# One tail rearranged: normalisation and additions moved between engines, and constant products in TensorE's waits

**Profile.** The page is one execution under the profiler, slowest core; times in us unless marked ns, Lnnn a source line. Parts: engine busy times, 40 slices in busy tenths (PEclk is TensorE's granted clock), DMA queues, the critical chain, the costliest instruction groups (busy, mean ns, idle before and its releaser), DMA issues.

```text
span 576.0 us, 10033 instructions
## 1 busy us (share of the span) xinstructions
PE 470.9 (82%) x2704; PEld 423.7 (74%) x2705; DVE 406.0 (70%) x675; ACT 197.6 (34%) x475; POOL 232.0 (40%) x259
## 2 busy tenths in 40 slices
PE   0667767259999999999999999999999945297574
PEld 0666656159999999999999999999999933285442
DVE  4798899757777777777777777777777617838634
ACT  0145674313333333333333233323333206024254
POOL 0414735223444443443344334434443259925330
PEclk9997886769999999999999999999999986587779
DMA  8507700467777666555655666666665435000003
GB/s 220 171 0 165 167 2 2 118 168 215 207 205 207 200 194 203 199 198 194 200 199 199 199 199 199 199 199 199 200 198 170 120 121 215 1 1 0 0 1 110
DMA packets 58256, 85.89 MB, mean 149 GB/s; under 512 B 8388, under 2 KB 49476, under 8 KB 58006
## 3 DMA queue, kind: packets, MB, share of 16 engines
q1 hardware_dynamic: 49540, 50.29, 29.3%
q0 software_dynamic: 7952, 35.23, 20.0%
q10 hardware_dynamic: 738, 0.05, 0.1%
HBM read 42.84 MB, written 10.13 MB: 92 GB/s over the span
## 4 chain that ended last, share of the span: by engine, by line
PE 68%; DVE 20%; DMA 4%; issue 2%; POOL 2%; ACT 2%; SPq 1%; DVEq 0%; POOLq 0%
PE ps L848 62%; PE ps L975 4%; DVE arena L1320 3%; DMA k_early<-in_const 2%; DVE hood L1241 2%; DVE arena L1222 1%; DVE tile_e L1337 1%; DMA hood<-hood 1%; PE ps L910 1%; DVE stats L1195 1%; DVE arena L1327 1%; DVE tvar L1254 1%; PE ps L1162 1%; DMA hood<-hoods,src_idx 1%; DVE tail L1494 1%
## 5 line engine op out<-in xcount | busy, mean ns | idle before, releaser
L848 PE MATMUL ps<-wt_parts,hood_parts 128*128 x852 | 186.7, 355 | 15.6 <-DVE hood_parts L1423 15.6
L848 PEld LDWEIGHTS ps<-wt_parts,hood_parts 128*128 128x128 f32 x852 | 144.7, 191 | 16.7 <-issue 16.1
L571 POOL DMA_INDIRECT mixed<-loop_sb,dst_idx x71 | 70.1, 987 | 176.2 <-DVE loop_sb L1413 172.2
L1407 DVE STREAM_TRANSPOSE ps<-hood 128x896 f32<-128x896 f32 x71 | 130.5, 1838 | 13.7 <-DMA hood<-hood 8.6
L732 ACT ACTIVATE loop_sb<-ps 128x384 f32<-128x384 f32 x71 | 34.9, 491 | 223.6 <-PE ps L848 223.6
L1417 DVE COPY loop_sb<-ps 128x384 f32<-128x384 f32 x71 | 39.6, 558 | 67.5 <-PE ps L975 67.3
L848 PE MATMUL ps<-wt_high,hood_parts 128*128 x284 | 73.3, 339 | 0.0
L848 PEld LDWEIGHTS ps<-w_sb,loop_sb 128*128 128x128 f32 x426 | 58.5, 191 | 19.6 <-issue 1.0
L566 POOL DMA_INDIRECT hood<-hoods,src_idx x48 | 47.7, 994 | 35.7 <-DMA hood<-hood 16.6
L848 PE MATMUL ps<-w_sb,loop_sb 128*128 x426 | 57.2, 270 | 0.7 <-DVE loop_sb L1417 0.7
L848 PE MATMUL ps<-wt_whole,loop_sb 128*128 x142 | 57.3, 484 | 0.0
(11 more groups left out here) (241 smaller groups left out, 653.8 us busy)
## 6 DMA issues: line engine op xcount, KB each, us to landing
hood<-hood SPq DMA_DIRECT2D x192, 112.0 KB
hood<-loop_sb SPq DMA_DIRECT2D x92, 112.0 KB
hoods<-turn SPq DMA_DIRECT2D x4, 1164.0 KB, 17.0
tail<-mixed SPq DMA_DIRECT2D x8, 384.0 KB, 6.1
arena<-in_x SPq DMA_DIRECT2D x4, 384.0 KB, 6.9
w_sb<-in_w SPq DMA_DIRECT2D x1, 1152.0 KB, 15.0
hood<-in_x SPq DMA_DIRECT2D x1, 1152.0 KB, 7.0
out<-hood SPq DMA_DIRECT2D x6, 192.0 KB, 2.1
```

The costliest lines, as they stand in the source:

```text
L571: pool.indirect_dma_start(mixed[:, :], bass.IndirectOffsetOnAxis(ap=dst_idx[:, t:t + 1], axis=0), res[:, t % RING, :], None).then_inc(scat ...
L848: return pe.matmul(o, lhsT, rhs, start=first, stop=last, **more)
L1407: dve.transpose(turned.rearrange("p (k i t) -> p t k i", k=KC, t=QUART), quarters_sb[s % TURN].rearrange("p (t j k) -> p t k j", t=QUART, ...
```

**Timings so far.**

| what | value |
|---|---|
| time, median of 3 runs | 575.84 us (575.12 to 581.09) |
| profiled execution: its own time / its span | 577.94 us / 576.0 us |
| TensorE busy / VectorE / ScalarE / GpSimd | 82% / 70% / 34% / 40% of the span |
| mean granted TensorE clock | 0.915 |
| chain that ended last: TensorE / VectorE / ScalarE | 68% / 20% / 2% of the span |

**Task.**

```python
# layer 0: two of eight experts for each position, weighted
eo = stack([expert(x, ...) for e in range(8)]);  y = (wk * gathered).sum(axis=1)
# the layers stand in a residual block with a group norm ahead of each (in the kernel: group_norm(0), group_norm(1))
# layer 1, on the normalised input
x1 = c1x1(x, conv1_w); x_0, x_05, x_1 = split(x1)
Fre = frft2d(x_05, 0.5); mag, pha = abs(Fre), angle(Fre)
mag_out = c1x1(c3x3(mag * mask1) * mask1 + c1x1(mag * mask2) * mask2); pha_out = c1x1(pha)
ifrft = abs(frft2d(mag_out * exp(1j * pha_out), -0.5))
fre = rfft2(x_1); mo, po = c1x1(abs(fre)), c1x1(angle(fre)); x_1o = irfft2(mo * exp(1j * po))
out = c1x1(concat([c1x1(x_0), ifrft, x_1o]))
```

**Patch.** Five things are changed in the tail. In the second group norm VectorE normalises half of the blocks (images 0 and 1) and ScalarE the other half (images 2 and 3), by a scale and a shift. The copy of u out of PSUM is made in two halves. The linear path's bias and addition become one operation of VectorE on PSUM for each group, four of them after the theta addition and four after yc; ScalarE's copies and GpSimd's additions of this path go. The products of the Fourier part (into bank 6) come ahead of those of the phase (into bank 5), and one linear product moves behind a wait. At six places TensorE multiplies an identity with 384 columns of constants, 4 to 12 times, into a bank that nobody reads at that time (`keep_warm`). The declarations are left out of the diff.

```diff
@@ -414,6 +415,7 @@
         WHOLE_DVE = 2
         SPLIT_FIRST, SPLIT_LATE = 3, E - 2
         BANDS_EARLY = 2
+        LIN_EARLY = 4
         HOT_POOL = 3
 
         def by_pool(s):
@@ -638,11 +640,6 @@
             pool.tensor_tensor(mout, mp[:, 0:FCH, 0, :], cst(MASK_OUT).unsqueeze(1).to_broadcast([128, FCH, P]),
                                ALU.mult).then_inc(masked, 1)
 
-            for g in range(NG):
-                pool.wait_ge(lin_copied, g + 1)
-                at = slice(g * 512, (g + 1) * 512)
-                pool.tensor_tensor(residual(g * 512, 512), residual(g * 512, 512), lin[:, at], ALU.add).then_inc(lin_added, 1)
-
 
         @block.scalar
         def _(act):
@@ -767,9 +764,20 @@
             act.activation(fold2[:, :], ps[0:C, 6, 0:C], ACT.Copy)
             act.activation(bias2[:, :], ps[0:C, 6, C:C + 1], ACT.Copy).then_inc(small_copied, 1)
 
-            act.wait_ge(u_ready, 1)
-            act.activation(u.rearrange("p c w -> p w c"), ps[:, :, :].rearrange("p n (w c) -> p (n w) c", c=128)[:, :, 0:2 * CH],
-                           ACT.Copy).then_inc(u_copied, 1)
+            act.wait_ge(shift_ready, 1)
+            for q in range(GL):
+                at = slice(q * W // GL, (q + 1) * W // GL)
+                for b in range(B // 2, B):
+                    last = act.activation(columns(gn)[:, at, b * H:(b + 1) * H],
+                                          columns(residual(q * TOK // GL, TOK // GL))[:, :, b * H:(b + 1) * H],
+                                          ACT.Identity, scale=grstd[:, 1, b:b + 1], bias=tail_shift[:, b:b + 1])
+                last.then_inc(gn_shared, 1)
+            for h in range(2):
+                at = slice(h * W // 2, (h + 1) * W // 2)
+                act.wait_ge(u_ready, h + 1)
+                act.activation(u[:, :, at].rearrange("p c w -> p w c"),
+                               ps[:, 4 * h:4 * h + 4, :].rearrange("p n (w c) -> p (n w) c", c=128)[:, :, 0:2 * CH],
+                               ACT.Copy).then_inc(u_copied, 1)
 
             for h in range(2):
                 act.wait_ge(t1_ready, h + 1)
@@ -783,16 +791,10 @@
                 act.activation(re[:, 2 * h:2 * h + 2, :], v[:, :, 0, :], ACT.Copy)
                 act.activation(im[:, 2 * h:2 * h + 2, :], v[:, :, 1, :], ACT.Copy).then_inc(z_copied, 1)
 
-            def linear(g):
-                act.wait_ge(lin_ready, g + 1)
-                act.activation(lin[:, g * 512:(g + 1) * 512], ps[0:C, LIN_BANK[g], :], ACT.Identity, bias=bias2[:, 0:1]).then_inc(lin_copied, 1)
-
             act.wait_ge(mag2_ready, 1)
             act.activation(mp[:, :, 0, :], mag2, ACT.Sqrt).then_inc(mag_ready, 1)
             act.wait_ge(ratio_ready, 1)
             act.activation(e1, e3, ACT.Arctan).then_inc(atan_ready, 1)
-            for g in range(4):
-                linear(g)
 
             act.wait_ge(rmix_ready, 1)
             for k in range(FCH):
@@ -800,8 +802,6 @@
                 act.activation(theta[:, FCH + k, :], ps[:, 6, (2 * k + 1) * P:(2 * k + 2) * P], ACT.Identity, bias=b)
                 last = act.activation(amp[:, FCH + k, :], ps[:, 6, 2 * k * P:(2 * k + 1) * P], ACT.Identity, bias=b)
             last.then_inc(rmix_copied, 1)
-            for g in range(4, 6):
-                linear(g)
             act.wait_ge(angle_ready, 1)
             act.wait_ge(filled, 4)
             act.activation(sin_t, theta, ACT.Sin).then_inc(trig_ready, 1)
@@ -812,8 +812,6 @@
                 last = act.activation(amp[:, k, :], ps[:, 7, k * P:(k + 1) * P], ACT.Identity,
                                       bias=small_sb[:, k, S_B_MAG:S_B_MAG + 1])
             last.then_inc(amp_ready, 1)
-            for g in range(6, NG):
-                linear(g)
 
             act.wait_ge(r_ready, 1)
             v = ps[:, 1, :].rearrange("p (k s r) -> p s k r", k=FCH, s=2)
@@ -1046,6 +1044,11 @@
 
 
 
+            def keep_warm(bank, n):
+                for _ in range(n):
+                    mm(ps[:, bank, 0:3 * 128], ident, k_sb[:, :])
+
+            keep_warm(5, 12)
             for g in range(NG):
                 pe.wait_ge(y_ready, g + 1)
                 if g >= 4:
@@ -1061,7 +1064,9 @@
             mm(ps[0:C, 6, 0:C], fold1[:, :], c2a_sb[:, :])
             mm(ps[0:C, 6, C:C + 1], c2a_sb[:, :], b0_sb[:, :]).then_inc(small_ready, 1)
 
+            keep_warm(5, 8)
             group_norm(1)
+            keep_warm(5, 4)
 
 
             pe.wait_ge(c1_padded, 1)
@@ -1069,11 +1074,14 @@
             for w in range(W):
                 if w % (W // GL) == 0:
                     pe.wait_ge(gn_ready, GL + w * GL // W + 1)
+                    pe.wait_ge(gn_shared, w * GL // W + 1)
+                half_no, at = divmod(w, W // 2)
                 last = mm(ps[:, w // 4, w % 4 * 128:(w % 4 + 1) * 128], columns(gn)[:, w, :], c1_sb[:, CH:])
-            last.then_inc(u_ready, 1)
+                if at == W // 2 - 1:
+                    last.then_inc(u_ready, 1)
 
             pe.wait_ge(ld["spectral"], 16)
-            pe.wait_ge(u_copied, 1)
+            pe.wait_ge(u_copied, 2)
             for k in range(NCH):
                 last = mm(ps[:, 1 + k // 2, (k % 2) * 2 * P:(k % 2 + 1) * 2 * P],
                           u[:, k * C4:(k + 1) * C4, :].rearrange("p c w -> p (c w)"), cst(F_RE if k < FCH else W_RE, 2))
@@ -1092,7 +1100,7 @@
 
             def linear(g):
                 if g == 5:
-                    pe.wait_ge(lin_copied, 3)
+                    pe.wait_ge(lin_added, 3)
                 mm(ps[0:C, LIN_BANK[g], :], fold2, gn[:, g * 512:(g + 1) * 512]).then_inc(lin_ready, 1)
 
             pe.wait_ge(z_copied, 2)
@@ -1103,6 +1111,7 @@
                 return kmix[:, m * FCH + k, o * C4:(o + 1) * C4, :].rearrange("p c w -> p (c w)")
 
 
+            keep_warm(7, 4)
             pe.wait_ge(kron_ready, 4 * FCH + 2)
             pe.wait_ge(masked, 1)
             for o in range(FCH):
@@ -1117,24 +1126,26 @@
             pe.wait_ge(pha_ready, 1)
             for o in range(FCH):
                 for k in range(FCH):
-                    last = mm(ps[:, 5, o * P:(o + 1) * P], mix_chunk(2, k, o), mp[:, k, 1, :], k == 0, k == FCH - 1)
-            last.then_inc(pmix_ready, 1)
-            for o in range(FCH):
-                for k in range(FCH):
                     last = mm(ps[:, 6, o * 2 * P:(o + 1) * 2 * P], mix_chunk(3, k, o),
                               mp[:, FCH + k, :, :].rearrange("p s r -> p (s r)"), k == 0, k == FCH - 1)
             last.then_inc(rmix_ready, 1)
+            for o in range(FCH):
+                for k in range(FCH):
+                    last = mm(ps[:, 5, o * P:(o + 1) * P], mix_chunk(2, k, o), mp[:, k, 1, :], k == 0, k == FCH - 1)
+            last.then_inc(pmix_ready, 1)
             pe.wait_ge(comb_ready, 1)
             for o in range(FCH):
                 for k in range(FCH):
                     last = mm(ps[:, 7, o * P:(o + 1) * P], mix_chunk(1, k, o), comb[:, 0, k, :], k == 0, k == FCH - 1)
             last.then_inc(mmix_ready, 1)
-            for g in range(4, 6):
-                linear(g)
+            linear(4)
+            pe.wait_ge(lin_added, 1)
+            keep_warm(1, 5)
             pe.wait_ge(angle_ready, 1)
+            linear(5)
             for g in range(6, NG):
                 linear(g)
-            pe.wait_ge(lin_copied, 4)
+            pe.wait_ge(lin_added, 4)
 
             pe.wait_ge(yc_ready, 1)
             for k in range(NCH):
@@ -1144,7 +1155,7 @@
                 if k % 2:
                     last.then_inc(r_ready, 1)
 
-            pe.wait_ge(lin_copied, NG)
+            pe.wait_ge(lin_added, NG)
             pe.wait_ge(r_copied, 1)
             mm(ps[:, 3, :], cst(G_RE), rf[:, 1:3, :, :].rearrange("p s k r -> p (s k r)"), True, False)
             mm(ps[:, 3, :], cst(G_IM), rf[:, 0:2, :, :].rearrange("p s k r -> p (s k r)"), False, True).then_inc(s_ready, 1)
@@ -1216,9 +1228,11 @@
                 dve.wait_ge(var_out, n + 1)
                 dve.tensor_scalar(gvar[:, n, :], ps[0:C, 7, B:2 * B], EPS, None, ALU.add).then_inc(rstd_in, 1)
                 dve.wait_ge(rstd_out, n + 1)
+                if n == 1:
+                    dve.scalar_tensor_tensor(tail_shift, gmean[:, 1, :], -1.0, grstd[:, 1, :], ALU.mult, ALU.mult).then_inc(shift_ready, 1)
                 for q in range(GL):
                     at = slice(q * W // GL, (q + 1) * W // GL)
-                    for b in range(B):
+                    for b in range(B if n == 0 else B // 2):
                         last = dve.tensor_scalar(columns(dst)[:, at, b * H:(b + 1) * H],
                                                  columns(src(q * TOK // GL, TOK // GL))[:, :, b * H:(b + 1) * H],
                                                  gmean[:, n, b:b + 1], grstd[:, n, b:b + 1], ALU.subtract, ALU.mult)
@@ -1487,6 +1501,15 @@
             for o in range(FCH):
```

(16 more changed lines are left out.)

**After the run.** Change in run time: -1.6%.

The changed kernel took 566.55 us as a median of 4 runs (565.78 to 570.23), the kernel before 577.34 us beside it. The ratio on record is 0.984, with a 95% interval of 0.9804 to 0.9877; the quotient of the two medians, 0.981, lies within it. By the ratio the gain is about 9 us, by the interval 7 to 11. The profiled execution has a span of 564.7 us against 576.0.

A forecast was written before the change was run, and what follows sets the result against it. The prediction took the last 110 us as a serial chain through VectorE, TensorE and ScalarE. Its terms, -4.9 - 0.5 - 5.7 + 2.1 - 1.6 - 0.5 + 0.5, gave -10.6 us: 565.5 us, range 561 to 571.

The forecast's parts named there:

- The 64 products that make u end 4.9 us earlier: TensorE after the second group norm: 64 products in about 7.3 instead of 10.71 us, starting about 1.4 us earlier.
- the 35 records in 4 us: TensorE's product rate at full clock, read from the profile before; from it 64 products were put at about 7.3 us.
- The 0.5 us set aside for late constants: Tail on TensorE: constant products that end late may cost 0.5 us, counted as a loss.
- The last quarter of the normalised data: Second group norm: with half the blocks on ScalarE it comes about 6 us earlier, and TensorE becomes the limit.
- The copy of u in two halves: Behind the u products: halving the copy gives 0.5 us more.
- GpSimd's additions gone, 5.7 us: VectorE's angle and its reduction: six operations, each about 0.95 us shorter without GpSimd's additions, give back 5.7 us.
- Four linear additions on VectorE ahead of the angle's reduction, net 2.1 slower: VectorE ahead of the angle's reduction: four additions now stand in the chain, net 2.1 us longer.
- The three parts, +2.8, +0.6 and -1.2: Ahead of the reduction: four additions +2.8 us, theta addition no longer hidden +0.6, ScalarE copies hidden -1.2.
- The 16 products after yc, 1.6 faster: TensorE after yc: products kept warm take about 3.4 instead of 5.01 us, so 1.6 us less.
- The products with the mixing matrices, up to 2.5 faster, of which 0.5 was counted: TensorE's mixing products: up to 2.5 us gained if the shorter wait keeps the clock up; 0.5 counted.
- The strongest way to the other side: Tail: clock falls anyway, slow constants delay mean, u and linear products some 5 us each: about 580 us; slower 0.02.
- transfers bound the loop ahead of the tail: Loop before the last 110 us: transfers bind it, and they are over when the tail begins.

**Why the prediction was right.**

It said 565.5 us, 10.6 us faster, within 561 to 571. The measured time was 566.55 us, a ratio of 0.984 and so about 9 us by the timed runs; in the two profiled executions the tail got 11.5 us shorter. The main cause is that the two halves of the change work together. The rearranged tail gives TensorE shorter waits: ahead of the 16 products with the mixing matrices it waited 3.50 us, where the kernel before with the constants alone had 7.27, and the 3.8 us between them are what GpSimd no longer costs VectorE in the angle. The constants fill part of the waits that are left. So TensorE's granted clock stayed at 1.00 from 502 us to the end of its work, and from the second group norm on it fell to 0.50 once, where before it fell four times with work still to come. Without the constants the changed kernel took 574.95 us, 0.9977 of the time before. With the constants alone the kernel before took 575.21 us, 0.9968. Both together gave 0.984. The shared normalisation, the halved copy and the swapped order of products were not taken back one by one; their parts below are read from the two traces.

Term by term:

- *The 64 products that make u end 4.9 us earlier: 4.0 measured.* Their own length was right, 7.3 us expected and 7.31 measured, though with some luck: the 35 records in 4 us were read in a stretch whose mean clock was 0.92, and that count takes in records that reach over the stretch's edges (four neighbouring 1 us stretches there count 44). The start was the step that missed: 1.4 us earlier was expected, and 0.6 came, since the four constants ahead of them ran at half clock until 501.1 us and held them until 501.3, while the first data lay ready at 500.4. The 0.5 us set aside for late constants went there. In the kernel without these four, which took 569.16 us, the products started 0.9 us earlier and took 10.72 us. The last quarter of the normalised data came 4.3 us earlier (15.3 us behind the first statistics instead of 19.5) and not the 6 that was expected. That cost nothing, as TensorE was the limit: it needed 4.1 us more behind that quarter.
- *The copy of u in two halves, 0.5: 0.4 measured* (0.61 us after the last product instead of 1.04).
- *GpSimd's additions gone, 5.7 us: 5.7 measured.* Four VectorE operations of the angle fell from about 1.65 to 0.70 us each (3.8), and three of the angle's reduction from 4.03 to 2.14 together (1.9). That GpSimd is the cause was shown by additions on unused data put back beside six VectorE operations: these were 0.72 us longer each, and the kernel took 573.23 us. The Trainium skill, in "SBUF — State Buffer", section "Who interferes with whom", says that a VectorE instruction with two inputs in SBUF contends with a GpSimd instruction that reads SBUF. The trace agrees: VectorE's operations took 1.65 us while GpSimd's of about 1.6 us ran beside them, and 0.70 as soon as those ended.
- *Four linear additions on VectorE ahead of the angle's reduction, net 2.1 slower: 2.1 measured.* From the end of the products with the mixing matrices to the start of the reduction it took 3.4 us instead of 1.3. (The three parts, +2.8, +0.6 and -1.2, add up to 2.2; the four additions took 2.72.)
- *The 16 products after yc, 1.6 faster: 1.3 measured* (3.71 instead of 5.03 us).
- *The products with the mixing matrices, up to 2.5 faster, of which 0.5 was counted: 2.15 measured* (2.90 instead of 5.05 us). This term was sized too small, and it is the largest miss. Here the two halves of the change meet: with the constants alone these products took 5.51 us, without constants 4.57, and with GpSimd's additions put back 5.50, as the clock fell within the longer wait. Part of the 2.15 is luck of the execution: a kernel that is the same up to there, with the same wait, lost the clock in them and took 4.52 us.

Sum as measured: -4.0 - 0.4 - 5.7 + 2.1 - 1.3 - 2.15 = -11.45 us, against 11.5 between the two executions. The mechanism held, but that the forecast came so close to the number is in part luck: the miss of 0.9 us at u and that of 1.65 us at the mixing matrices have opposite signs, and by the timed runs the gain is nearer to 9 us than to 11.5.

One effect was not foreseen and could not be seen in the sum: the final projection. It kept full clock before and after, so it adds nothing to the difference. Without any constants the rearranged kernel lost the clock 1.1 us into it in the profiled execution, and from its start to the end took 15.3 us instead of 11.5. That is 3.8 of the 9.1 us by which that tail is longer; the rest is in the products for u (1.5), those with the mixing matrices (1.7) and the linear products with those after yc (2.1). With only the four constants ahead of the projection left out the clock fell in it too, and it took 13.0 us; the kernel's time, 567.73 us, can't be told from that of the change.

The strongest way to the other side was that the clock falls all the same and constants at half clock hold products back by some 5 us each. In the changed kernel this happened once behind the second group norm, ahead of u, and held the products up by 0.9 us.

The prediction also took it that transfers bound the loop ahead of the tail. The page of the kernel before gives transfers 4% of the chain that ended last and TensorE 68%. No term of the sum rests on it.

**What to carry to other kernels.**

In a serial chain the work of another engine that nobody waits for can still lengthen the chain: look for operations of the same form with two lengths, and for who runs beside the long ones. TensorE's clock ties gains together: a shorter wait may save the clock for the products behind it, and constants in a wait did more here once the waits were short (alone the two halves gained 2.4 and 2.6 us in the tail, together 11.5), so price the two together and not one by one. Constants should end before the data is due: at half clock a record of 384 columns took 0.64 us instead of 0.33.

**What the runs showed of the hardware that was not expected.**

Two kernels that are the same up to the products with the mixing matrices, with the same wait of 3.5 us ahead of them, differed: in the execution of one the granted clock stayed at 1.00, in that of the other it fell to 0.50 about 1.1 us into the products. Ahead of the same products it fell, 0.5 us into them, behind a wait of only 1.89 us in the kernel without any constants, and held through one of 1.88 us in the kernel that lacked only those ahead of the convolution. Likewise the four constants ahead of u took 4.52 us in the changed kernel, with a fall to 0.50 at 497.7 us behind waits of 0.72 and 1.15 us, and 2.83 us at 1.00 in another execution with waits of 0.72 and 1.31 us. The Trainium skill, in "TensorE: Matmul & The Clock Gate", section "What's actually happening", puts it so: "the default state is throttled, and activity releases the throttle." The traces agree as far as waits are concerned, and they show besides that the fall can come while the engine is busy again, and that one trace of one kernel doesn't settle whether it comes.

With GpSimd's additions put back on unused data, VectorE's operation with a single tensor input from SBUF was slowed as much as those with two: 1.15 instead of 0.43 us, so 0.72 longer, like the others.
